# Node rounds: the second query group in the other bank, turns head by head, and a new order of folds, gates and pads

### Which function is being tuned?

```python
x = x + tanh(g_xattn[0]) * L0_xattn(layernorm(x), ctx)   # 16 heads of 64, adapters, 4 image tokens
x = x + tanh(g_ffn[0]) * L0_ffn(layernorm(x))            # 8 experts of 512, the best 2 are used
x = x + tanh(g_xattn[1]) * L1_xattn(layernorm(x), ctx)   # 8 heads of 16, 512 keys
x = x + tanh(g_ffn[1]) * L1_ffn(layernorm(x))            # six nodes, each an attention:

nodes = {-1: inputs}
for c in range(6):
    nsrc = min(c + 1, 5)
    snode = c - nsrc
    q = ew[c, 0] * (nodes[c - 1] @ We[eq] + be[eq])
    k = ew[c, 1] * (nodes[snode] @ We[ek] + be[ek])
    v = ew[c, 2] * (nodes[snode + nsrc // 2] @ We[ev] + be[ev])
    o = mha(q, k, v, Wq[c], Wk[c], Wv[c], Wo[c])          # 8 heads of 16, 256 queries, 256 keys
    nodes[c] = act_w[c] * o + q
out = layernorm(nodes[5])
```

### What does the change do?

The second query group (g = 1) of each step from step 3 on is written to columns 384 to 511 of the other bank, and its lo rows are made by VectorE instead of ScalarE. The exponentials count one by one, and the first half of a turn waits for one head alone. The order of turns, scores, values and outputs within a step is new. GpSimd makes the query pairs of step 3 before the lo strips of round 1's keys, and from round 2 on those of the round's second half after four of the eight lo strips instead of after all. The first strips (`first_keys` and what follows) use another bank for the second key group, and its parts are made after the second strip instead of first (ScalarE) or last (VectorE). Node folds move from after chunks 3, 5, 7, 9 to before chunk 0 and after 2, 4, 6; the router's gates are made one or two chunks later. There are fewer matmuls that only keep TensorE busy. In the last rounds some VectorE instructions change places.

```diff
-FOLD_AT = (3, 5, 7, 9)
+FOLD_AT = (2, 4, 6)
...
 FIRST_KEYS = [(t, n) for t in range(TT) for n in range(H1 // 2)]
+def exps(place, n=1):
+    first = before(TT)
+    return place + 1 if place < first else first + 2 * (place - first) + n + 1
...
-            return ps[:, 2 if i == 0 and g else 6 + i % TT, 128 * g:128 * g + 128]
+            if i == 0 and g:
+                return ps[:, 2, 128:256]
+            if i <= TT:
+                return ps[:, 6 + i % TT, 128 * g:128 * g + 128]
+            return ps[:, 7 - i % TT, 384:512] if g else ps[:, 6 + i % TT, 0:128]
...
             key_pads(1, 0, every)
+            pair_queries(TT + 1)
             key_pads(1, 1, every)
-            pair_queries(TT + 1)
             pair_queries(TT + 2)
...
                 key_pads(c, 0, every)
-                key_pads(c, 1, every[0:8])
+                key_pads(c, 1, every[0:2])
+                key_pads(c, 1, every[2:4])
                 pair_queries(2 * c + 2)
-                key_pads(c, 1, every[8:])
+                key_pads(c, 1, every[4:6])
+                key_pads(c, 1, every[6:8])
             for i in range(2 * NODES + 1, STEPS):
...
             hidden(1)
+            pe.wait_ge(Z["xk_done"], 2)
+            fold_node(0)
             for n in range(CHUNKS // 2):
...
-                    fold_node(FOLD_AT.index(n))
+                    fold_node(FOLD_AT.index(n) + 1)
...
-            def turn(i, u):
+            def turn(i, u, half=None):
...
                 at = before(i) + u
-                pe.wait_ge(Z["r_exp_done"], at + 1)
+                pe.wait_ge(Z["r_exp_done"], exps(at, 1 if half is None else half))
+                blocks = range(4) if half is None else range(2 * half, 2 * half + 2)
                 if at >= 2:
...
                     pe.wait_ge(Z["qs_done"], 2)
+                if (i, u) == (TT, 0):
+                    pe.wait_ge(Z["k1_lo"], TT)
                 if (i, u) == (TT, 1):
                     pe.wait_ge(Z["nk_lo_done"], 2)
-                for n in range(4):
+                for n in blocks:
                     last = pe.transpose(ps[:, 2 + u % 2, 128 * n:128 * n + 128], pq[:, at % 4, 128 * n:128 * n + 128], ident)
-                last.then_inc(Z["r_turned"], 1)
+                if half != 0:
+                    last.then_inc(Z["r_turned"], 1)
...
                     pe.wait_ge(Z["raw_scaled"], NODES)
+                if i + 1 < STEPS:
+                    pe.wait_ge(Z["qs_done"], 2 * i + 4)
                 edge, x = f_o[:, r - 1, 0, :], nodes[:, r - 1, 128 * t:128 * t + 128]
...
                 for g in range(2):
-                    last = mm(ps[:, 4 + t, 128 * g:128 * g + 128], f_k[:, 0, 128 * g:128 * g + 128], nodes[:, 0, 128 * t:128 * t + 128],
-                              start=True, stop=True)
-                last.then_inc(Z["k0_full"], 1)
+                    if g and t:
+                        pe.wait_ge(Z["k1_lo"], t)
+                    elif g:
+                        pe.wait_ge(*copied(TT - 1, UNITS[0] - 2))
+                    mm(ps[:, 2 if g else 4 + t, 128 * t:128 * t + 128], f_k[:, 0, 128 * g:128 * g + 128], nodes[:, 0, 128 * t:128 * t + 128],
+                       start=True, stop=True).then_inc(Z["k1_full" if g else "k0_full"], 1)
...
             queries(2)
-            keep_busy(2, 5)
+            keep_busy(0, 5)
             x3_T(1)
-            keep_busy(2, 3)
+            keep_busy(0, 3)
             first_keys(1)
             second_keys(1)
-            keep_busy(2, 8)
+            keep_busy(0, 4)
...
                     if i > TT:
-                        turn(i - 1, 2)
+                        turn(i - 1, 2, 0)
+                        turn(i - 1, 2, 1)
                     if 1 < r < NODES:
...
                     if i > TT:
-                        turn(i - 1, 3)
+                        turn(i - 1, 3, 0)
+                        turn(i - 1, 3, 1)
                     r_scores(i, 1)
+                    if i > TT:
+                        inverses(i - 1)
+                        r_values(i - 1, 0)
                     if i == TT:
...
                     if i > TT:
+                        r_values(i - 1, 1)
+                    r_scores(i, 2)
+                    turn(i, 0, 0)
+                    if i > TT:
+                        output(i - 1)
+                    turn(i, 0, 1)
+                    turn(i, 1, 0)
+                    r_scores(i, 3)
+                    if i + 1 < STEPS:
+                        queries(i + 1)
+                    turn(i, 1, 1)
+                    node_values(r - 1)
+                else:
+                    if i > TT:
+                        turn(i - 1, 2, 0)
+                        turn(i - 1, 2, 1)
+                    r_scores(i, 0)
+                    r_scores(i, 1)
+                    if i > TT:
+                        turn(i - 1, 3, 0)
+                        turn(i - 1, 3, 1)
                         inverses(i - 1)
...
                         output(i - 1)
-                    turn(i, 0)
+                    turn(i, 0, 0)
+                    turn(i, 0, 1)
+                    turn(i, 1, 0)
                     r_scores(i, 3)
...
                         queries(i + 1)
-                    node_values(r - 1)
-                    turn(i, 1)
-                else:
-                    if i > TT:
-                        turn(i - 1, 2)
-                    r_scores(i, 0)
-                    r_scores(i, 1)
-                    if i > TT:
-                        turn(i - 1, 3)
-                        inverses(i - 1)
-                        r_values(i - 1, 0)
-                        r_values(i - 1, 1)
-                    r_scores(i, 2)
-                    if i > TT:
-                        output(i - 1)
-                    turn(i, 0)
-                    if i + 1 < STEPS:
-                        queries(i + 1)
-                    r_scores(i, 3)
-                    turn(i, 1)
+                    turn(i, 1, 1)
             node_edges(STEPS - 1)
...
                     a.activation(gw[:, 1, :], gw[:, 0, :], ACT.Exp).then_inc(Z["gap_exp"], 1)
+                if n == FOLD_AT[0]:
+                    fold_copy(0)
                 if n - 2 in FOLD_AT:
-                    fold_copy(FOLD_AT.index(n - 2))
+                    fold_copy(FOLD_AT.index(n - 2) + 1)
                 if n >= CHUNKS // 2 - H1:
...
                     act.wait_ge(Z["f_b_lo"], 1)
-                for g in range(2):
-                    bias = cst[:, C_XQT + g:C_XQT + g + 1] if r == 0 else f_b[:, 1, r - 1, g:g + 1]
-                    if i == 0 and g:
-                        last.then_inc(Z["qt_first"], 1)
-                        act.wait_ge(Z["q_full"], 1)
-                    last = a.activation(qt[:, g, 128 * t:128 * t + 128], query_place(i, g), ACT.Identity, bias=bias,
-                                        scale=cst[:, C_LOROWS:C_LOROWS + 1])
-                last.then_inc(Z["qt_done"], 1)
-            def r_exp(i, u):
+                bias = cst[:, C_XQT:C_XQT + 1] if r == 0 else f_b[:, 1, r - 1, 0:1]
+                a.activation(qt[:, 0, 128 * t:128 * t + 128], query_place(i, 0), ACT.Identity, bias=bias,
+                             scale=cst[:, C_LOROWS:C_LOROWS + 1]).then_inc(Z["qt_done"], 1)
+            def r_exp(i, u, half=None):
...
                 for n, j in enumerate(at):
+                    if half not in (None, n):
+                        continue
                     h = 4 * g + j
-                    last = a.activation(pq[:, place % 4, nk * n:nk * n + nk], ps[:, score_bank(i, u), nk * n:nk * n + nk], ACT.Exp,
-                                        bias=r_nm[:, t, h:h + 1], accum_out=r_sum[:, t, h:h + 1])
-                last.then_inc(Z["r_exp_done"], 1)
+                    a.activation(pq[:, place % 4, nk * n:nk * n + nk], ps[:, score_bank(i, u), nk * n:nk * n + nk], ACT.Exp,
+                                        bias=r_nm[:, t, h:h + 1], accum_out=r_sum[:, t, h:h + 1]).then_inc(Z["r_exp_done"], 1)
...
                 act.wait_ge(Z["k0_full"], t + 1)
-                a.activation(k_first[:, 0, 128 * t:128 * t + 128], ps[:, 4 + t, 128:256], ACT.Identity,
-                             bias=f_b[:, 2, 0, 1:2]).then_inc(Z["k1_hi"], 1)
                 for n in range(H1 // 2):
+                    if n == 2:
+                        act.wait_ge(Z["k1_full"], t + 1)
+                        a.activation(k_first[:, 0, 128 * t:128 * t + 128], ps[:, 2, 128 * t:128 * t + 128], ACT.Identity,
+                                     bias=f_b[:, 2, 0, 1:2]).then_inc(Z["k1_hi"], 1)
                     rows = slice(32 * n, 32 * n + 32)
-                    a.activation(kpad[rows, 0, 0, n, 128 * t:128 * t + 128], ps[rows, 4 + t, 0:128], ACT.Identity,
+                    a.activation(kpad[rows, 0, 0, n, 128 * t:128 * t + 128], ps[rows, 4 + t, 128 * t:128 * t + 128], ACT.Identity,
                                  bias=f_b[rows, 2, 0, 0:1]).then_inc(Z["k0_hi"], 1)
...
             silu(1)
```

(58 more changed lines are left out.)

### What does the profiler show before the change?

One profiled execution on the slowest core, in us unless ns is written; L12 is line 12 of the kernel. 1 busy time (PEld: TensorE's weight loads), 2 busy tenths in 40 slices (PEclk: granted clock), 3 DMA queues, 4 the chain that ended last, 5 costly groups with the idle time before them and its releaser, 6 DMA issues.

```text
span 252.1 us, 5922 instructions; the slowest of 8 cores (251.0 to 252.1 us)
## 1 busy us (share of the span) xinstructions
PE 236.4 (94%) x1981; PEld 185.8 (74%) x1981; DVE 198.9 (79%) x496; ACT 177.5 (70%) x505; POOL 123.9 (49%) x241
## 2 busy tenths in 40 slices
PE   8989999999999999899999999997999999998992
PEld 8755756776767677899887778876777777776771
DVE  5499979788785749976668895887798888888783
ACT  2455967786664437488957885677898989898970
POOL 5089955643030866995013001684176584848410
PEclk9999999999999999999999999999999999999997
DMA  6995302173068700000000000000000000000000
GB/s 118 256 327 133 104 15 93 30 242 107 0 221 231 257 15 0 0 3 0 3 1 3 0 3 4 0 0 0 3 5 1 3 0 3 0 4 0 3 4 21
DMA packets 4157, 13.92 MB, mean 55 GB/s; under 512 B 640, under 2 KB 1568, under 8 KB 3744
## 3 DMA queue, kind: packets, MB, share of 16 engines
q1 hardware_dynamic: 4128, 13.54, 18.3%
HBM read 13.41 MB, written 0.13 MB: 54 GB/s over the span
## 4 chain that ended last, share of the span: by engine, by line
PE 55%; POOL 14%; DVE 13%; ACT 9%; issue 8%; POOLq 0%; ACTq 0%; DVEq 0%
POOL kpad L621 10%; PE ps L828 6%; PE ps L845 6%; PE ps L1110 5%; PE ps L817 5%; PE ps L1140 3%; PE ps L976 3%; PE ps L1095 3%; ACT pq L1491 3%; PE ps L873 3%; POOL kpad L632 3%; PE ps L956 2%; PE ps L1092 2%; ACT parts L1477 2%; PE ps L856 2%
## 5 line engine op out<-in xcount | busy, mean ns | idle before, releaser
L1491 ACT ACTIVATE pq<-ps,r_nm 128x256 f32<-128x256 f32 (+1 forms) x112 | 55.8, 509 | 4.6 <-DVE r_nm L1924 3.6
L1924 DVE TENSOR_REDUCE r_nm<-ps 128x2 f32<-128x512 f32 (+1 forms) x64 | 43.4, 684 | 6.0 <-PE ps L1092 4.9
L1110 PE MATMUL ps<-cst,pq 128*128 128x128 f32 x256 | 38.0, 275 | 2.4 <-ACT pq L1491 1.5
L1110 PEld LDWEIGHTS ps<-cst,pq 128*128 128x128 f32 x256 | 28.9, 140 | 9.8 <-ACT pq L1491 6.7
L1369 ACT ACTIVATE pq<-ps,nm 128x508 f32<-128x508 f32 x32 | 22.0, 687 | 19.5 <-DVE nm L1713 19.1
L632 POOL TENSOR_SCALAR kpad<-parts 64x128 fp32r<-64x128 f32 x56 | 16.9, 302 | 31.7 <-DVE parts L1916 27.8
L1497 ACT COPY w<-ps 128x512 f32<-128x512 f32 x32 | 18.9, 591 | 9.5 <-PE ps L1110 9.0
L1491 ACT ACTIVATION_READ_ACCUMULATOR pq<-ps,r_nm 128x1 f32 x112 | 23.2, 207 | 0.0
L1930 DVE COPY w<-ps 128x512 f32<-128x512 f32 x32 | 21.9, 684 | 1.5 <-PE ps L1110 1.1
L1095 PE MATMUL ps<-kpad,parts 128*128 128x512 f32 x64 | 21.8, 442 | 0.7 <-DVE parts L1916 0.2
L1713 DVE TENSOR_REDUCE nm<-ps 128x1 f32<-128x508 f32 x32 | 21.6, 676 | 0.0
(11 more groups left out here) (276 smaller groups left out, 581.8 us busy)
## 6 DMA issues: line engine op xcount, KB each, us to landing
raw<-in_raw SPq DMA_DIRECT2D x6, 640.0 KB, 5.4
w<-in_w2T SPq DMA_DIRECT2D x2, 1024.0 KB, 7.5
w<-in_w1T SPq DMA_DIRECT2D x1, 2048.0 KB, 11.1
probs<-in_up SPq DMA_DIRECT2D x2, 512.0 KB, 8.9
w_qo<-in_w_qo SPq DMA_DIRECT2D x1, 512.0 KB, 11.6
w_kvc<-in_kc SPq DMA_DIRECT2D x1, 384.0 KB, 5.9
w_kvc<-in_w_kv SPq DMA_DIRECT2D x1, 384.0 KB, 8.6
w<-in_w_ipa SPq DMA_DIRECT2D x1, 384.0 KB, 12.6
```

What stands on the lines that cost most here:

```text
L1110: last = pe.transpose(ps[:, 2 + u % 2, 128 * n:128 * n + 128], pq[:, at % 4, 128 * n:128 * n + 128], ident)
L1491: last = a.activation(pq[:, place % 4, nk * n:nk * n + nk], ps[:, score_bank(i, u), nk * n:nk * n + nk], ACT.Exp, bias=r_nm[:, t, h:h + 1] ...
L1924: v.tensor_reduce(r_nm[:, t, 4 * g + at[0]:4 * g + at[-1] + 1], ps[:, score_bank(i, u), :].rearrange("p (n k) -> p n k", n=len(at)), AX.X, ...
```

### What were the times without the change?

| | before |
|---|---|
| time, median of 3 runs | 254.18 us (254.04 to 255.08) |
| the profiled execution's own time | 253.96 us |
| its span | 252.1 us (cores 251.0 to 252.1 us) |
| PE busy | 236.4 us (94%) |
| DVE busy | 198.9 us (79%) |
| ACT busy | 177.5 us (70%) |
| POOL busy | 123.9 us (49%) |
| granted TensorE clock | 0.994 (core 0) |
| exponentials of the node rounds and the attention before them, L1491 | x112, 55.8 us busy, 509 ns each |
| row maxima, L1924 | x64, 43.4 us busy, 684 ns each |
| key strips by GpSimd, L621 | x40 and x40, 16.0 us busy each |

### Did it help?

The kernel now needs 2.4% less time.

The changed kernel takes 247.93 us (median of 5 runs, 247.82 to 249.99) against 254.18 us before: a ratio of 0.9763, 95% interval 0.9728 to 0.9798, so it is 6.3 us or 2.4% faster. In the profiled execution (249.99 us) seven cores have a span of 244.7 to 245.4 us and core 1 has 248.1 us.

A forecast was written before the change was run, and what follows sets the result against it. No engine was taken as the sole bound of the node rounds; the order of hand-overs sets the pace. Gains of 1.25 + 0.4 + 2.5 + 0.5 = 4.65 us took 254.2 to 249.6 us, range 246.5 to 253.3 us.

The forecast's parts named there:

- The wait at the start of the rounds: Start of the node rounds: making query pairs before eight lo strips on POOL removes the scores' wait, 1.25 us.
- The first key strips: Start of the rounds: a moved strip and k_first part make the last rest ready 0.7 us earlier, 0.4 us counted.
- The steady rounds: Ten steady steps: one lo row goes to VectorE, turns go by halves, pairs pass four strips; 0.25 us each, 2.5 us.
- The experts: Experts stage: two fold copies of 0.37 and 0.36 us, moved forward, fall partly under TensorE's work; 0.5 us.
- The way to a slower kernel: VectorE gets 0.3 us more per step, delaying row maxima, and earlier folds delay first chunks: 256.0 us; slower chance 0.08.

### Why was the prediction right, and where a term was off?

The forecast was 249.6 us in a range of 246.5 to 253.3 us; the kernel takes 247.93 us, down from 254.18 us. Three changes carry it: on core 0 the experts stage is 2.43 us shorter, the start of the node rounds 2.23 us and four of the six rounds together 2.06 us. The first comes from the new places of the weight folds and of the router's gates, the term that I had sized at 0.5 us. The other two come mainly from GpSimd's pairs ahead of the strips and from the lo rows of the queries, shared between ScalarE and VectorE: with the one put back the kernel took 251.19 us, with the other 251.06 us. The time fell inside the range, but of the four terms of the sum one was a fifth of what it should have been, and one did not come at all; that these two errors have opposite signs is luck.

**The wait at the start of the rounds: right, and too small.** I said that the wait of 1.25 us for the query pairs of step 3, behind eight lo strips on GpSimd, would go. With GpSimd's old order put back alone the wait was 1.91 us and the start took 31.21 instead of 29.52 us: 1.69 us for a term of 1.25 us. The start also needs the lo rows on VectorE: with them back on ScalarE it took 30.73 us. The parts overlap, so these losses do not add up to the 2.23 us.

**The first key strips: wrong.** I said that the last rest of the first strips would be ready earlier, and counted 0.4 us. VectorE's first row maximum behind these rests came 10.74 us behind the norm's power instead of 10.52 us, 0.22 us later. TensorE now waits 1.09 us there for VectorE's rest of the first half's second key group, a wait that the kernel before didn't have. The new order of the strips, the filling matmuls that were taken away and the changed places on VectorE's list were not run by themselves, so what each does to the time stays open.

**The clock: not foreseen.** Behind the wait of 1.91 us two of eight cores ran TensorE at 0.50 to 0.71 of its clock for 4 us. On one of them, at 0.58 and 0.56, the start of the rounds took 1.56 us longer, and the kernel with GpSimd's old order took 251.19 instead of 247.93 us where core 0 had lost 2.0 us. The Trainium skill, TensorE: Matmul & The Clock Gate, Part 1, states that the array's clock is throttled by default, at 1.2 GHz, and that activity releases it to 2.4 GHz. The trace agrees with the two levels, with 1.00 in most windows and a fall to 0.50 behind a stretch in which TensorE was busy for 0.91 of 2 us. The fall is not certain in any one case: seven of eight cores of the changed kernel kept 1.00 behind such a stretch, and in the profiled execution of the kernel before all eight kept it behind their wait for the pairs.

**The steady rounds: right in size, and mostly in cause.** I counted 0.25 us a step; a round of two steps fell from 13.81 to 13.29 us, 0.26 us a step over eight steps. The main cause in the rounds is that VectorE makes one of the two lo rows beside ScalarE: with both put back on ScalarE, and the other bank kept, a round took 13.79 us. The way from ScalarE's start on the rows to the next scores is 0.94 us with one row on each engine and 1.32 us with both on ScalarE. As this move also frees ScalarE for 0.35 us in each step, no run tells the shorter way from the lighter load. TensorE's new order with halved turns is worth 0.15 us a round, GpSimd's pairs ahead of four strips 0.08 us, and the lo rows alone in the old kernel 0.27 us. So the lo rows had to move for the orders to matter: without that move the new orders gave nothing on balance over four rounds (55.15 against 55.22 us), with it 0.25 us a round.

While both groups share a bank, VectorE makes its lo rows only behind ScalarE's, as the diff still has it in steps 1 and 2. On that order the Trainium skill, PSUM — Partial Sum Buffer, section "PSUM bank collisions raise a hardware error", states that two engines must not touch the same bank on the same partitions at once, reads included. No run here shows such a collision.

**The experts: the mis-sized term.** I counted 0.5 us, from two fold copies of 0.37 and 0.36 us on the chain. With folds and gates put back alone the stage took 35.60 instead of 33.18 us and the kernel 250.11 us: the term is 2.4 us, of which the folds have 1.69 and the gates 0.73 us. I read two rows of a chain and not the stretches in which they stood. Over 97.9 to 104.5 us the chain was VectorE's, over 114.9 to 121.6 us ScalarE's, while TensorE counted 9.3 to 10 us busy of ten. In the changed kernel the chain of the whole stage, 94.2 to 127.7 us, is TensorE's work alone. I had no term for the gates at all. The 1.9 us that this term was short, less the 0.32 us that the attention ahead of the rounds lost, are the 1.6 to 1.7 us by which the forecast was too high.

**The way to a slower kernel: not taken.** VectorE's busy share did rise, from 33.60 to 36.46 us of 40 (185 to 225 us), and a lo row costs it 0.40 us where I had said 0.3 us; ScalarE's busy time fell from 36.35 to 35.43 us, and the rounds became shorter. The earlier folds did not delay the first chunks either. The attention ahead of the rounds did lose, 22.96 to 23.28 us, and all of it lies ahead of the first query pairs (4.10 us behind the norm's power before, 4.42 us after), where the diff puts VectorE's lo rows ahead of its first stack; that cause is read from the diff and not from a run of its own.

### What carries over to other kernels?

When work with no one waiting for it (a fold of weights) shares engines with a chain, put it where the chain leaves TensorE, and read the whole stretch in which the chain runs through another engine, not the one row that will move. When two engines work one after the other on two halves of a hand-over, give each engine a half, in banks that don't meet; here it was worth 0.25 us a step with the new orders and 0.13 us a step without them, though the engine that got more work was 84% busy before. That an engine stands on the listed chain does not say what a step on it is worth: undoing GpSimd's order, which the chain ran through in three rounds, moved a round by 0.08 us, where I had expected 0.5 us or more from four strips of 0.48 us. Parts of a change that lean on each other don't add up: undoing the lo rows, GpSimd's order, the experts' part and TensorE's list one at a time cost 3.1, 3.3, 2.2 and 1.4 us, 10 us together, for a change of 6.3 us.

### What did the runs show of the hardware?

A wait of TensorE of one or two microseconds can cost nearly as much again: behind the same wait of 1.91 us in one execution, one core ran at 0.58 and 0.56 of the clock for 4 us and lost 1.56 us, and six others kept 1.00 and lost little or nothing. The windows of 2 us don't tell them apart: the core that fell had 1.01 and 1.08 us busy, one that kept its clock 0.44 and 1.65 us, and another 1.08 and 1.02 us. With eight cores the slowest counts, so the metric pays for such a fall more often than a single core does.
